# Splitting the channel sums around the output projection, with z's last channels first

## What was changed

On TensorE the sums of token tiles 0 and 1 go ahead of the output projection and those of tiles 2 and 3 stay behind it. They are written to MM[3] in place of TP[0], so they no longer wait for ScalarE's reading of TP; the transposes no longer wait for the copy of `y`, while z's group ZA, which uses MM[3], now does. The group BZ (into MM[0]) goes before ZA, ScalarE computes the second half of `dec` before the first, and the last group CB waits for both. On ScalarE the copy of `y` goes ahead of the cast `uchi`. The first two groups of the attention wait for the last copy of `y`.

```diff
--- before.py
+++ after.py
@@ -440,6 +440,12 @@
                     if i >= 3:
                         ac.wait_ge(s["pe_o"], 2 * (i - 2))
                     ac.copy(sghi[:, i % 3], sig[:]).then_inc(s["ac_sghi"], 1)
+                if 2 <= i:
+                    k = i - 2
+                    ac.wait_ge(s["pe_y"], k + 1)
+                    if k >= 1:
+                        ac.wait_ge(s["dv_x"], TPC * k)
+                    ac.copy(y[:], MM[3][:, 0:TPC]).then_inc(s["ac_y"], 1)
                 if i < STEPS:
                     ac.wait_ge(s["dv_conv"], 6 * (i + 1))
                     if i >= 2:
@@ -447,17 +453,11 @@
                     ac.copy(uchi[:, p], uc[:, p]).then_inc(s["ac_uchi"], 1)
                 if c == 3 and l + 1 < LAYERS:
                     act_w(ac, "u", l + 1)
-                if 2 <= i:
-                    k = i - 2
-                    ac.wait_ge(s["pe_y"], k + 1)
-                    if k >= 1:
-                        ac.wait_ge(s["dv_x"], TPC * k)
-                    ac.copy(y[:], TP[0][:, 0:TPC]).then_inc(s["ac_y"], 1)
                 if 1 <= i <= STEPS:
                     k = i - 1
-                    for h in range(H2):
+                    for h in (1, 0):
                         ac.wait_ge(s["pe_bz"] if h else s["pe_z"], k + 1)
-                        if h == 0 and k >= 1:
+                        if h and k >= 1:
                             ac.wait_ge(s["dv_scan"], k)
                         r = slice(P - PH[h], P)
                         ac.activation(dec[0:PH[h], h, :, 1:], MM[0 if h else 3][r, :].rearrange("p (b s) -> p b s", b=BPC),
@@ -745,8 +745,6 @@
             pe.wait_ge(s["ac_xn"], TPC * (j + 1))
             if j >= 1:
                 pe.wait_ge(s["ac_h"], 2 * j)
-            if j >= 4:
-                pe.wait_ge(s["ac_y"], min(j - 3, STEPS))
             if j >= STEPS + 3:
                 pe.wait_ge(s["ac_h2"], 2 * (j - STEPS - 2))
             for h in range(H2):
@@ -782,6 +780,15 @@
                     r.then_inc(s["pe_ph"], 1)
                 if 2 <= i:
                     k = i - 2
+                    def sums(tiles):
+                        for t in tiles:
+                            for h in range(H2):
+                                r = pe.matmul(MM[3][:, t:t + 1], hc[0:PH[h], k % 2, h, t * P:(t + 1) * P], ones[0:PH[h], 0:1],
+                                              start=(h == 0), stop=(h == 1))
+                        return r
+
+                    pe.wait_ge(s["dv_hc"], 2 * (k + 1))
+                    sums((0, 1))
                     pe.wait_ge(s["dv_sglo"], 2 * (k + 1))
                     pe.wait_ge(s["lo_wo"], k // NC + 1)
                     for t in range(TPC):
@@ -791,16 +798,7 @@
                                  sghi[:, k % 3], sglo[:, k % 3], slice(t * P, (t + 1) * P), rows=True)
                         if t % 2:
                             r.then_inc(s["pe_o"], 1)
-
-                    pe.wait_ge(s["dv_hc"], 2 * (k + 1))
-                    pe.wait_ge(s["ac_h"], 2 * min(i + 2, STEPS + 2))
-                    if k >= 1:
-                        pe.wait_ge(s["ac_y"], k)
-                    for t in range(TPC):
-                        for h in range(H2):
-                            r = pe.matmul(TP[0][:, t:t + 1], hc[0:PH[h], k % 2, h, t * P:(t + 1) * P], ones[0:PH[h], 0:1],
-                                          start=(h == 0), stop=(h == 1))
-                    r.then_inc(s["pe_y"], 1)
+                    sums((2, 3)).then_inc(s["pe_y"], 1)
                 if 1 <= i <= STEPS:
                     k = i - 1
                     pe.wait_ge(s["dv_uclo"], 2 * (k + 1))
@@ -809,19 +807,19 @@
                     z = whi["z"], wlo["z"]
                     if i == 1:
                         pe.wait_ge(s["dv_phi"], 4)
-                    if k >= 1:
-                        pe.wait_ge(s["dv_hc"], 2 * k)
-                    five(pe, MM[3][:], *z, ZA, *x).then_inc(s["pe_z"], 1)
                     if i < STEPS:
                         pe.wait_ge(s["ac_u"], 2 * i + 1)
                     five(pe, MM[0][:], *z, BZ, *x).then_inc(s["pe_bz"], 1)
+                    if k >= 1:
+                        pe.wait_ge(s["ac_y"], k)
+                    five(pe, MM[3][:], *z, ZA, *x).then_inc(s["pe_z"], 1)
                     if i < STEPS:
                         pe.wait_ge(s["ac_sig"], 2 * i + 1)
                     five(pe, MM[1][:], *z, BA, *x).then_inc(s["pe_b"], 1)
                     if i < STEPS:
                         pe.wait_ge(s["ac_sig"], 2 * i + 2)
                     five(pe, MM[2][:], *z, CA, *x).then_inc(s["pe_c"], 1)
-                    pe.wait_ge(s["ac_dec"], 2 * k + 1)
+                    pe.wait_ge(s["ac_dec"], 2 * k + 2)
                     five(pe, MM[3][0:DB, :], *z, CB, *x).then_inc(s["pe_c"], 1)
 
 
@@ -836,6 +834,7 @@
                 if a < 2:
                     pe.wait_ge(s["dv_hc"], 2 * STEPS)
                     pe.wait_ge(s["ac_dec"], 2 * STEPS)
+                    pe.wait_ge(s["ac_y"], STEPS)
                 else:
                     pe.wait_ge(s["dv_as"], 2 * (a - 1))
                 five(pe, MM[m + 1][:], awhi, awlo, slice(P, 2 * P), *x).then_inc(s["pe_f"], 1)
```

## The computation

```python
def _block(x, g, bt, Wi, bi, cw, cb, wd, bd_, wB, bB_, wC, bC_, wo, bo):
    h = _layernorm(x, g, bt)
    uv = h @ Wi.T + bi
    u, v = (uv[..., :D], uv[..., D:])
    uc = _dwconv_causal(u, cw, cb)
    delta = jax.nn.softplus(uc @ wd.T + bd_)      # decay = exp(-delta)
    Bm = uc @ wB.T + bB_
    Cm = uc @ wC.T + bC_
    y = _selective_scan(uc, delta, Bm, Cm)        # h = h*decay + uc*Bm; y = sum over channels of h*Cm
    y = y * jax.nn.sigmoid(v)
    return x + (y @ wo.T + bo)
```

## The kernel as it stood

| quantity | before |
|---|---|
| median of three runs | 781.08 us (780.06 to 784.23) |
| the profiled execution's own time | 785.5 us |
| span of that execution in the profile | 783.8 us |
| PE busy | 651.2 us (83%) |
| DVE busy | 487.9 us (62%) |
| ACT busy | 401.0 us (51%) |
| POOL busy | 260.0 us (33%) |
| mean granted clock of TensorE | 0.886 |
| sums of hc, first to last start | 75.7 to 340.6 us |

### One profiled run, no edit

How to read it: one execution, slowest core, us unless ns; L and a number is a source line. 1 busy time by engine, 2 the same in 40 slices (tenths; PEclk the granted TensorE clock), 3 DMA queues, 4 the chain that set the end, 5 groups by cost and what they waited for, 6 DMA issues and landing times. The chain is left out here.

```text
span 783.8 us, 11261 instructions
## 1 busy us (share of the span) xinstructions
PE 651.2 (83%) x3918; PEld 548.1 (70%) x3918; DVE 487.9 (62%) x1099; ACT 401.0 (51%) x961; POOL 260.0 (33%) x234
## 2 busy tenths in 40 slices
PE   0467999999889999976774688687899799999995
PEld 0345777777778778766763588655777599999992
DVE  5478998889898799757874255525466332333333
ACT  2657666667676666335732488645455232222220
POOL 5746566766765566300111222212000011111110
PEclk9968989899998898796986589989799799999998
DMA  8300001000000000000000200033500179899962
GB/s 209 61 0 2 6 20 31 11 26 1 31 12 6 0 1 1 1 0 1 0 1 0 61 1 2 0 90 92 222 1 1 35 229 308 291 325 322 333 197 90
DMA packets 24024, 59.17 MB, mean 75 GB/s; under 512 B 5792, under 2 KB 12960, under 8 KB 23968
## 3 DMA queue, kind: packets, MB, share of 16 engines
q1 hardware_dynamic: 19616, 53.69, 21.5%
q0 software_dynamic: 4352, 4.77, 3.0%
HBM read 53.68 MB, written 1.57 MB: 70 GB/s over the span
## 5 line engine op out<-in xcount | busy, mean ns | idle before, releaser
L686 DVE SCALAR_TENSOR_TENSOR uc<-u,pc,uc 128x512 f32<-128x512 f32 x96 | 84.5, 941 | 12.5 <-ACT uc L427 12.5
L1409 DVE SCALAR_TENSOR_TENSOR ac<-mm,b1b,gl 128x128 f32<-128x128 f32 x128 | 36.1, 345 | 84.3 <-ACT gl L1240 84.2
L1240 ACT ACTIVATE gl<-mm,b1b 128x128 f32<-128x128 f32 x128 | 36.5, 368 | 98.3 <-PE mm L1584 98.3
L1105 POOL DMA_DIRECT2D oall<-osb x32 | 22.2, 692 | 193.5 <-DVE osb L1401 191.6
L169 PE MATMUL mm<-uchi,whi_z 128*128 128x512 f32 (+1 forms) x160 | 77.5, 484 | 3.1 <-ACT dec L463 3.0
L169 PE MATMUL mm<-uchi,wlo_z 128*128 128x512 f32 (+1 forms) x160 | 74.2, 464 | 0.0
L308 ACT ACTIVATE xn<-X,nb,rs 128x192 f32<-128x192 f32 x80 | 37.3, 537 | 60.1 <-DVE nb L498 60.1
L1578 PE MATMUL mm<-sl2T,w1b 128*128 128x128 f32 x512 | 64.0, 279 | 1.9 <-DVE sl2T L1388 1.5
L1578 PEld LDWEIGHTS mm<-sl2T,w1b 128*128 128x128 f32 x512 | 62.6, 195 | 2.7 <-DVE sl2T L1388 1.9
L169 PE MATMUL mm<-hhi,whi_u 128*128 128x512 f32 x96 | 42.4, 442 | 20.1 <-DVE hhi L177 10.8
L1596 PE MATMUL op<-w2b,ac 128*128 128x192 f32 x256 | 50.2, 339 | 0.2 <-DVE ac L1409 0.2
(11 more groups left out here) (265 smaller groups left out, 1738.3 us busy)
## 6 DMA issues: line engine op xcount, KB each, us to landing
w1b<-w SPq DMA_DIRECT2D x32, 768.0 KB, 8.9
w2b<-w SPq DMA_DIRECT2D x32, 384.0 KB, 5.0
wsl<-wsl SPq DMA_DIRECT2D x8, 576.0 KB, 4.5
b2b<-b SPq DMA_DIRECT2D x32, 96.0 KB, 7.2
oall<-osb POOLq DMA_DIRECT2D x32, 96.0 KB, 7.6
wst_z<-wz SPq DMA_DIRECT2D x4, 576.0 KB, 4.7
wst_u<-wu SPq DMA_DIRECT2D x4, 384.0 KB, 3.9
out<-X SPq DMA_DIRECT2D x8, 192.0 KB, 1.9
```

The lines of the kernel that those rows point to most:

```text
L686: dv.scalar_tensor_tensor(out=o, in0=u[r, p, h, :, k:k + S], scalar=pc[r, l, h, W1 + k - 1:W1 + k], in1=o, op0=ALU.mult, op1=ALU.add).then ...
L1105: pl.dma_start(oall[row_of(k):row_of(k) + NB * (MN - 1) + 1:NB], osb[:, k % 2, :]).then_inc(s[f"st_o{k % 2}"], 16)
L1240: ac.activation(gl[:, n % 2, c, :], MM[2 * (n % 2) + 1][:, c * P:(c + 1) * P], ACT.Gelu_apprx_tanh, bias=b1b[:, k, HID // P + c:HID // P + ...
L1409: dv.scalar_tensor_tensor(out=ac2[:, n % 2, c, :], in0=MM[2 * (n % 2)][:, c * P:(c + 1) * P], scalar=b1b[:, k, c:c + 1], in1=gl[:, n % 2, ...
```

## On the chip

Slower: a run takes 1.3% more time than it did.

The changed kernel took 792.09 us (median of 4 runs, 788.97 to 794.11); the kernel before took 781.23 us beside it (4 runs, 780.06 to 784.23). The ratio is 1.0131, with a 95% interval of 1.0085 to 1.0176: it is slower by some 10 us. The two profiled executions took 785.5 us before and 792.1 us after by their own time, so the traces hold only 6.6 us of the difference; that of before was one of its longest.

What follows compares the result with a forecast made beforehand. VectorE and TensorE were taken to run nearly level in the tower, in turns of some 17.7 us. The sum was 781.1 - 3.5 (tower gain) + 3.2 (draining turns), or 780.8 us, range 775 to 786.

Steps and rivals of the forecast that it cites:

- The draining turns: Half the sums, needing `hc`, go ahead of the projection: 0.9 us lost in the first turn, 2.3 in the second, together 3.2.
- The gain in the tower: In the tower, TensorE's 4.8 us of gaps ahead of the sums go, partly passed on: 3 to 4 us gained.
- The copy of `y` and the order of z: In the tower, copying `y` earlier helps little; BZ ahead of ZA still leaves the large half of `inp` needing group b.
- The way to the other side: Tower chains take turns being last, so gaps and waits shrink together: about 9 us less 3.2, 775 us; faster had chance 0.27.

## Looking back

### Why the prediction was wrong

The forecast was 780.8 us, level with before, from a gain of 3 to 4 us in the tower and a loss of 3.2 us in the two draining turns; slower had a chance of 0.18.

**The main cause.** In the two turns that drain the tower, half of the sums now stand ahead of an output projection that does not need `hc`. The projection, which ran while VectorE was making `hc`, now runs behind it, and projection and sums go for the most part at half the clock. With the old order put back in those two turns alone, and all else of the change kept, the kernel took 782.4 us against 782.96 before; with the change whole it took 792.09 against 781.23.

**The draining turns, forecast at 3.2 us: the mechanism was right, the size was not.** The prediction counted the projection that loses its cover, 0.9 us in the first turn and 2.3 in the second, with durations read at the full clock. Where the clock stayed up this holds to a tenth: with only a wait for `hc` put ahead of the projection the first turn lost 0.9 us, and with matmuls filling the idle stretch the second lost 4.9 - 2.65 = 2.2 us. The trace of the changed kernel lost 10.0 us from `hc` to `y` over both turns. The other 7 us or so are the same matmuls at the lower level: those of the projection start 0.21 us apart and not 0.11, so that it takes 4.4 us in each turn in place of 2.3, and the sums take longer as well. The granted clock was 0.50 throughout both projections, where the kernel before had 1.00 in its own. Filling the idle stretches brought the kernel from a ratio of 1.0131 to one of 1.003, some 8 us, of which its trace shows 5.4 between `hc` and `y`. So the step that failed is the sum's silent term: that the moved matmuls would last as long as they did. With the gain that is not seen, below, it makes up most of the 11.3 us between 780.8 and 792.09.

**The gain in the tower, forecast at 3 to 4 us: not seen in the time.** This is the sum's second error. The waits that were to shrink did shrink: VectorE's for z's results went from 7.7 to 1.0 us between 60 and 318 us, those for `y` from 3.9 to 3.2, and the 4.8 us of gaps ahead of the sums are gone from the list of waits. But TensorE's waits for `hc` grew from 9.1 to 18.2 us in that stretch. VectorE was busy for 225.2 of the 252 us from 66 to 318 before and for 233.3 after, so its own chain is the likely limit. TensorE's granted clock over the same stretch rose from 0.88 to 0.95, which brought no time that can be seen either. With the loss in the draining turns taken out, the kernel was level with before, 0.9999 (0.9976 to 1.0023), so a net gain of more than 1.9 us is outside the interval. The traces can't size the tower's part: unchanged tower code took 254.1 us over 15 scans in one and 249.8 in another, the changed code 250.5 and 247.6. Part of any gain was given back: with the old order in the draining turns, `y` still came 5.6 us after `hc` in the first of them, not 4.0. So in this turn not all of the slow clock comes from the moved sums: ahead of its transposes TensorE idles for 2.90 us with the old order and for 2.92 with the new, where the kernel before had 1.13, and with either order the projection behind them begins at the lower clock. How the gain and this loss split stays open.

**The copy of `y` and the order of z: rightly held small.** z's wait for the copy cost TensorE nothing that can be seen in the tower, and the kernel that keeps both moves is level with before.

**The way to the other side was looked for in the wrong place.** The prediction's strongest alternative was a larger gain in the tower. The order's loss was known, and its worse case, the same loss at the lower clock, was left out of the range of 775 to 786 us.

**On the clock.** In the changed kernel TensorE idled for 2.92 us ahead of the transposes in the first draining turn and for 2.29 us ahead of the sums in the second, and the projections behind them ran 0.21 us per matmul, at a granted clock of 0.50. The Trainium skill, page "TensorE: Matmul & The Clock Gate", section "HAM oscillation — how this bites in real kernels", says that waits without matmuls put TensorE back to half clock, so that the burst behind the wait starts at the lower level. The trace of the second draining turn agrees in kind: 0.21 us per matmul behind an idle 2.29 us, 0.11 with that stretch filled; but the idle stretches here are shorter than the waits described there, and the measured ones decide. Idle time is not all of it. With the first turn's idle stretch filled, and TensorE idle for only 0.65 us between transposes and sums, the clock still fell, in the middle of the projection at 320.7 us. In the kernel before it fell too, with TensorE busy for the whole stretch from 328 to 336 us and a granted clock of 0.79 over it. What decides this was not tried.

### What to carry to other kernels

A reordering that is harmless in the steady turns of a pipelined loop has to be costed again in the turns that fill and drain it: there the work that covered a wait is missing, and what was a free input becomes the one that arrives last. When a move lets TensorE wait where it worked before, cost the matmuls behind the wait at both clock levels; here the clock cost about 7 us by the trace and the order 3.2. And when one engine's waits shrink, look at who waits in its place before counting them as time.

### What the runs showed of the hardware that was not expected

Twenty-one more matmuls made the changed kernel faster: 785.1 us, a ratio of 1.003, against 1.0131 without them.

The same wait need not cost the same. With only a wait for `hc` added, TensorE idled for 1.77 us in the first draining turn and the granted clock stayed at 1.00 until 328 us; it idled for 2.29 us in the second and the clock fell, though not at once: the projection began 0.11 us apart and went over to 0.21 us some 1.5 us later. The lower level then held into the attention, whose first ten matmuls took 4.4 us (343.81 to 348.25) where they took 2.45 in the kernel before (340.80 to 343.25).
